# Attention over adjacency biases: a second home for the first key half, and the first query half stacked by engine copies

### Which function is being tuned?

```python
h = jnp.maximum(_layernorm(x, axis=-1), 0.0)
q, k, v = (split_heads(h @ W.T) for W in (Wq, Wk, Wv))
a = jnp.einsum('bhnd,bhmd->bhnm', q, k) * D ** -0.5 + (adj + adj)[:, None]
row_nonzero = jnp.any(a != 0, axis=-1, keepdims=True)
p = jax.nn.softmax(jnp.where(row_nonzero, a, -jnp.inf), axis=-1)
p = jnp.where(jnp.isnan(p), 0.0, p)
o = jnp.einsum('bhnm,bhmd->bhnd', p, v).transpose(0, 2, 1, 3).reshape(B, N, D)
return x + o @ Wo.T
```

### Which lines change?

The second key half of the first group is split into a home of its own, a part of `v_sb` that is not yet in use, so that its split no longer waits for the first half's store. SyncE issues both stores before it issues the stacking loads. The first query half no longer goes through DRAM: ScalarE copies its high part, VectorE its low part, from `qf` to their rows of `q_stack`, eight copies of 32 partitions by 512 columns each, placed in both engines' order behind the evacuation of the pieces 2 and 3 and ahead of that of piece 4, the second query half. The split of the second query half waits for these copies in place of a store, and the waits of later stores and splits count from one less.

```diff
-         (W_V, 0), (W_V, 1), (W_V, 2), (W_V, 3), ("piece", 2), ("piece", 3), ("piece", 4), ("piece", 5),
+         (W_V, 0), (W_V, 1), (W_V, 2), (W_V, 3), ("piece", 2), ("piece", 3), ("stack", 0), ("piece", 4), ("piece", 5),
...
+        def split_home(kind, g, i):
+
+            if (kind, g, i) == ("k", 0, 1):
+                kept = v_sb[:, 1, 0:4, :].rearrange("p c e -> p (c e)")
+                return [kept[:, part * HALF:(part + 1) * HALF].bitcast(F32R) for part in (HI, LO)]
+            return [(kf if kind == "k" else qf)[:, part, :] for part in (HI, LO)]
+
+        def first_q_stack(part):
+
+            rows = [r for r in range(ROWS4) if r // 2 == part]
+            return [(q_stack[r * HD:(r + 1) * HD, h, 0:HALF], qf[h * HD:(h + 1) * HD, part, :]) for r in rows for h in range(HPG)]
...
+            def store_first_k(half):
+
+                sp.wait_ge(s_lo, splits_before(KQZ.index(("k", half)) + 1))
+                cols = slice(half * HALF, (half + 1) * HALF)
+                if half:
+                    kept = v_sb[:, 1, 0:4, :].rearrange("p c e -> p (c e)")
+                    sp.dma_start(k_split[:, :, cols], kept.rearrange("p (s n) -> p s n", s=2)).then_inc(s_k1dr, 16)
+                else:
+                    sp.dma_start(k_split[:, :, cols], kf[:].bitcast(F32)).then_inc(s_kdr, 16)
...
-                sp.wait_ge(s_kdr, 16 * (half + 1))
+                sp.wait_ge(s_k1dr if half else s_kdr, 16)
...
             for half in range(2):
-                store_split(KQZ.index(("k", half)), "k", 0, half)
+                store_first_k(half)
+            for half in range(2):
                 for r in range(ROWS4):
                     stack_first_k(half, r)
-            store_split(KQZ.index(("q", 0)), "q", 0, 0)
-            for r in range(ROWS4):
-                stack_q(0, 0, r)
...
                 pool.wait_ge(s_evac, n + 1)
-                if kind == "k" and (g or i):
-                    pool.wait_ge(s_kdr, 16 * (g * 2 + i))
-                if kind == "q" and (g or i):
-                    pool.wait_ge(s_qdr, 16 * (g * 2 + i))
+                if kind == "k" and g:
+                    pool.wait_ge(s_kdr, 16 * (2 * g - 1 + i))
+                if (kind, g, i) == ("q", 0, 1):
+                    pool.wait_ge(s_q0hi, HALF_BLOCKS)
+                    pool.wait_ge(s_q0lo, HALF_BLOCKS)
+                if kind == "q" and g:
+                    pool.wait_ge(s_qdr, 16 * (2 * g - 1 + i))
...
-                    pe.wait_ge(s_qst[0], 16 * ROWS4 * (g + 1))
+                    if g:
+                        pe.wait_ge(s_qst[0], 16 * ROWS4 * g)
+                    else:
+                        pe.wait_ge(s_q0hi, HALF_BLOCKS)
+                        pe.wait_ge(s_q0lo, HALF_BLOCKS)
...
+                elif what == "stack":
+                    act.wait_ge(s_hi, splits_before(KQZ.index(("q", 0)) + 1))
+                    for to, kept in first_q_stack(HI):
+                        act.copy(to, kept).then_inc(s_q0hi, 1)
...
+                elif what == "stack":
+                    dve.wait_ge(s_lo, splits_before(KQZ.index(("q", 0)) + 1))
+                    for to, kept in first_q_stack(LO):
+                        dve.tensor_copy(to, kept).then_inc(s_q0lo, 1)
```

More of the change, by code:

```diff
@@ L113 @@
          ("ln", 0), ("ln", 1), ("ln", 2), ("ln", 3), ("ln", 4), ("ln", 5), ("ln", 6), ("ln", 7), ("piece", 0), ("piece", 1),
-         (W_V, 0), (W_V, 1), (W_V, 2), (W_V, 3), ("piece", 2), ("piece", 3), ("piece", 4), ("piece", 5),
+         (W_V, 0), (W_V, 1), (W_V, 2), (W_V, 3), ("piece", 2), ("piece", 3), ("stack", 0), ("piece", 4), ("piece", 5),
          (W_O, 0), (W_O, 1), (W_O, 2), (W_O, 3), ("piece", 6))
-TURNED = tuple(what for what in FIRST if what[0] != "piece")
+TURNED = tuple(what for what in FIRST if what[0] not in ("piece", "stack"))
 STORES_AT = {2: ((W_K, 1), (W_K, 0), (W_Q, 1)), 3: ((W_Q, 0),), 8: ((W_K, 2), (W_Q, 2)), 12: ((W_K, 3), (W_Q, 3))}
@@ L120 @@
 ROWS4 = P // HD
+HALF_BLOCKS = ROWS4 // 2 * HPG
 STATS, STATS_STEP = 31, 4
@@ L247, in adj_attention_block @@
         s_k0 = sem("first_k_stacked")
+        s_k1dr = sem("first_second_k_half_in_dram")
+        s_q0hi, s_q0lo = sem("first_q_hi_stacked"), sem("first_q_lo_stacked")
         s_adj = [sem("adj_loaded_0"), sem("adj_loaded_1")]
@@ L350, in stack_k @@
             def stack_k(g, r):
-                sp.wait_ge(s_kdr, 16 * 2 * (g + 1))
+                sp.wait_ge(s_kdr, 16 * (2 * g + 1))
                 if g == 1:
@@ L362, in stack_q @@
                     sp.wait_ge(s_qk, (g - 1) * UPG + (half + 1) * UPG // 2)
-                sp.wait_ge(s_qdr, 16 * (2 * g + half + 1))
+                sp.wait_ge(s_qdr, 16 * (2 * g + half))
                 sp.dma_start(q_stack[r * HD:(r + 1) * HD, :, cols].bitcast(F32),
@@ L428, in store_split @@
             def store_split(n, kind, g, i):
-                if g and kind == "q":
-                    sp.wait_ge(s_qst[i], 16 * ROWS4 * g)
+                if kind == "q" and g + i > 1:
+                    sp.wait_ge(s_qst[i], 16 * ROWS4 * (g - 1 + i))
                 elif g == 1:
@@ L599, in split @@
                 else:
-                    hi, lo = ((kf if kind == "k" else qf)[:, part, :] for part in (HI, LO))
+                    hi, lo = split_home(kind, g, i)
                     whole = raw[:, done % RAWS, :]
                 pool.wait_ge(s_evac, n + 1)
-                if kind == "k" and (g or i):
-                    pool.wait_ge(s_kdr, 16 * (g * 2 + i))
-                if kind == "q" and (g or i):
-                    pool.wait_ge(s_qdr, 16 * (g * 2 + i))
+                if kind == "k" and g:
[5 more added lines that the diff above has]
+                    pool.wait_ge(s_qdr, 16 * (2 * g - 1 + i))
                 pool.tensor_copy(hi, whole).then_inc(s_hi, 1)
@@ L810, in _ @@
                     piece(i, 0, 1, BEFORE[i][0], 0, BEFORE[i][1])
-                else:
+                elif what != "stack":
                     turn_first(TURNED.index((what, i)), what, i)
```

### Where does the old version spend its time?

The page is one execution under the profiler, slowest core; times in us unless marked ns, Lnnn a source line. Parts: engine busy times, 40 slices in busy tenths (PEclk is TensorE's granted clock), DMA queues, the critical chain, the costliest instruction groups (busy, mean ns, idle before and its releaser), DMA issues.

```text
span 2782.9 us, 60513 instructions
## 1 busy us (share of the span) xinstructions
PE 2729.9 (98%) x23360; PEld 2207.8 (79%) x23360; DVE 2153.7 (77%) x4173; ACT 1966.3 (71%) x3537; POOL 732.4 (26%) x1062
## 2 busy tenths in 40 slices
PE   6999999999999999999999999999999999999998
PEld 5787788877888788787788878887787877888776
DVE  4778878877787777777778877787777788787786
ACT  3777877777776777777767777777777777677674
POOL 3313324132231323323132221422224132241100
PEclk9999999999999999999999999999999999999999
DMA  5966566685576855768557785577755676665662
GB/s 175 292 203 185 139 173 199 184 244 171 160 200 200 245 149 167 219 187 237 160 162 202 213 235 159 154 203 229 206 163 167 202 221 201 168 188 153 195 183 70
DMA packets 270828, 526.14 MB, mean 189 GB/s; under 512 B 21456, under 2 KB 109520, under 8 KB 268496
## 3 DMA queue, kind: packets, MB, share of 16 engines
q1 hardware_dynamic: 270544, 522.28, 64.9%
HBM read 400.56 MB, written 121.63 MB: 188 GB/s over the span
## 4 chain that ended last, share of the span: by engine, by line
PE 88%; DVE 8%; DMA 2%; issue 1%; ACT 1%; SPq 0%; POOL 0%; POOLq 0%; DVEq 0%
PE ps L692 28%; PE ps L707 16%; PE ps L682 15%; PE ps L745 11%; PE ps L756 7%; PE ps L780 6%; DVE prob L918 4%; DVE probT L928 2%; PE ps L763 2%; PE ps L717 1%; DMA q_stack<-q_split 1%; PE ps L768 1%; DVE o_norm L996 1%; DMA k_stack<-k_split 0%; DVE x_res L986 0%
## 5 line engine op out<-in xcount | busy, mean ns | idle before, releaser
L918 DVE CUSTOM_DVE_ANT_0 prob<-ps,adj_sb 128x1024 f32<-128x1024 f32 x1024 | 1249.4, 1221 | 279.2 <-PE ps L682 268.9
L840 ACT ACTIVATE prob<-prob,neg_max 128x1024 f32<-128x1024 f32 x1024 | 1180.9, 1153 | 195.8 <-DVE neg_max L918 193.6
L692 PE MATMUL ps<-ident,prob 128*128 128x128 f32 x8192 | 1081.5, 274 | 16.9 <-DVE probT L928 8.9
L692 PEld LDWEIGHTS ps<-ident,prob 128*128 128x128 f32 x8192 | 944.7, 140 | 186.3 <-issue 34.7
L928 DVE COPY probT<-ps 128x512 f32<-128x512 f32 x1024 | 703.2, 687 | 301.7 <-PE ps L707 181.6
L849 ACT COPY probT<-ps 128x512 f32<-128x512 f32 x1024 | 599.0, 585 | 371.8 <-PE ps L692 274.8
L682 PE MATMUL ps<-k_stack,q_stack 128*128 128x512 f32 x2048 | 662.2, 404 | 15.4 <-DMA q_stack<-q_split 15.4
L707 PE MATMUL ps<-probT,v_sb 128*32 128x256 f32 x8192 | 468.6, 381 | 0.0
L745 PE MATMUL ps<-hT_hi,w_proj 128*128 128x512 f32 x1024 | 441.7, 435 | 0.0
L682 PEld LDWEIGHTS ps<-k_stack,q_stack 128*128 128x128 f32 x2048 | 356.7, 189 | 72.0 <-issue 15.1
L707 PEld LDWEIGHTS ps<-probT,v_sb 128*32 128x32 f32 x8192 | 253.1, 110 | 200.2 <-issue 46.3
(11 more groups left out here) (82 smaller groups left out, 1747.5 us busy)
## 6 DMA issues: line engine op xcount, KB each, us to landing
adj_sb<-in_adj SPq DMA_DIRECT2D x256, 512.0 KB, 4.4
q_stack<-q_split SPq DMA_DIRECT2D x256, 256.0 KB, 5.7
k_stack<-k_split SPq DMA_DIRECT2D x124, 512.0 KB, 8.1
k_split<-kf SPq DMA_DIRECT2D x64, 512.0 KB, 4.6
q_split<-qf SPq DMA_DIRECT2D x64, 512.0 KB, 5.7
w_proj<-w_split SPq DMA_DIRECT2D x62, 512.0 KB, 3.8
o_split<-o_hl SPq DMA_DIRECT2D x120, 256.0 KB, 6.2
x_ln<-in_x SPq DMA_DIRECT2D x116, 256.0 KB, 4.4
```

Of the source, the lines that this page charges most:

```text
L692: mm = pe.transpose(ps[:, 4 + half, c * P:(c + 1) * P], prob[:, u % DEEP, (4 * half + c) * P:(4 * half + c + 1) * P], ident[:])
L840: act.activation(prob[:, u % DEEP, :], prob[:, u % DEEP, :], ACT.Exp, bias=neg_max[:, n % 2, u % PAIR:u % PAIR + 1], scale=-1.0, accum_out ...
L918: dve.tensor_tensor_reduce(prob[:, u % DEEP, :], ps[:, 2 * (u % 2):2 * (u % 2) + 2, :].rearrange("p h m -> p (h m)"), adj_sb[:, tile % 2, ...
```

### What were the times without the change?

| | |
|---|---|
| median of 3 runs | 2784.0 us |
| profiled execution: its own time | 2784.69 us |
| profiled execution: span | 2782.9 us |
| PE (TensorE matmul) busy | 2729.9 us, 98% |
| DVE (VectorE) busy | 2153.7 us, 77% |
| ACT (ScalarE) busy | 1966.3 us, 71% |
| POOL (GpSimd) busy | 732.4 us, 26% |
| DMA | 526.14 MB, mean 189 GB/s |
| chain that ended last | PE 88%; DVE 8%; DMA 2%; issue 1%; ACT 1% |

### What happened to the run time?

The kernel needs nearly the same time, 0.36% less.

The changed kernel takes 2775.01 us (median of 7 runs, 2772.18 to 2777.07), the kernel before 2784.41 us (7 runs, 2783.13 to 2785.43). By the medians it is 9.4 us faster. The ratio is 0.9964, with a 95% interval of 0.9953 to 0.9975, which is a gain somewhere between 7.0 and 13.1 us.

What follows compares the result with a forecast made beforehand. TensorE was taken to bound the whole span (98% busy), DRAM round trips the lead-in. First scores near 46.6 instead of 57.95 us, carried to the end, gave 2784.0 - 11.3 = 2772.7 us, range 2769.5 to 2776.5.

Steps and rivals of the forecast that it cites:

- The keys' own home: Ahead of the unit loop: second key split starts near 30.4 instead of 33.0 us, its store near 32.9 instead of 35.3 us.
- Its transfers: Ahead of the unit loop: one store and two stacks, 2.5 MB from 32.9 us, take 14.6 us less one latency.
- TensorE ... is free at about 46.3 us: Before the first scores: eight copies delay the second query evacuation and TensorE's work by 1 to 1.5 us, from 45.0 us.
- The shift should reach the end: From first scores to kernel end: the loop paces itself, so the earlier start arrives whole, 2784.0 - 11.3 = 2772.7 us.
- The way to the other side: Lead-in and first group change: dearer 32-partition copies and slower transfers give back 11 us and more, 2790 us; slower: 0.02.

### Why was the prediction right, and where its sum was off?

**The main cause.** The forecast was 2772.7 us, 11.3 us faster, because the first query half's trip through DRAM stood serially ahead of the first scores (the matmuls that open the unit loop). The time was 2775.01 us against 2784.41 us, 9.4 us faster. The cause is the earlier start of the unit loop (a unit is one head's 128 rows of scores), brought by taking that trip away: the first scores moved from 58.0 to 48.5 us. Two runs show it. With the query copies alone the kernel was 8.1 us faster (0.9971, 0.9961 to 0.9981); and with the full change but sixteen further copies that held ScalarE 10.2 us, so that the third unit's scores came at 63.50 us as before (63.60 us), nothing was left of the gain (1.0003, 0.9994 to 1.0013).

**The keys' own home.** The forecast let the earlier store of the second key half, which its own home allows, count on the path. Its transfers were sized rightly: keys stacked at 46.6 us, forecast 46.5 us. But they were not what came last. With the keys as before and only the query copied, the keys were stacked at 48.9 us, and TensorE reached the first scores later still (50.3 us), without a wait for them. A longer stretch at half clock (6.8 us against 3.4 us) made it so late: with that of the full change TensorE would have come at about 48.6 us, an estimate, and the home would then be worth a few tenths of a microsecond. With the two homes alone the kernel gained 1.6 us (0.9991, 0.9982 to 1.0001). The home matters only once TensorE comes sooner: with three of ScalarE's copies moved behind its other work, TensorE waited 1.3 us for the keys.

**The step that failed: "TensorE ... is free at about 46.3 us".** It was free at 48.4 us. The copies were priced at 0.51 us, from casts of 128 partitions out of PSUM; from SBUF, on 32 partitions, they took 0.64 us each (5.11 us for eight). They held the evacuation of the second query half until 40.69 us, where it had started at 38.80 us: 1.9 us instead of 1 to 1.5. And the clock was not in the sum: behind 2.50 us of idle time TensorE ran at half clock from 43.7 to 47.1 us, about 1.7 us lost (half of 3.4 us). That is most of the miss. Moving three of the copies took both away: full clock, free at 45 us, first scores at 46.5 us.

The Trainium skill, in "TensorE: Matmul & The Clock Gate" (section "HAM oscillation — how this bites in real kernels"), says that waits between bursts of matmuls drop the array to half its rate, so that the next burst begins slow. The trace agrees in kind: 0.51 of the clock behind 2.50 us of idle time. The waits in that section's example are longer; behind 1.7 us, at the first change of the head group in the kernel before, the clock stayed full.

The Trainium skill's "VectorE: DVE Perf Modes" (section "The TRN2 errata — SBUF-src ops pay a fixed extra latency per instruction") gives ScalarE 224 + N cycles from SBUF and 172 + N from PSUM, at 1.2 GHz; for 512 columns an estimate from it is 0.61 against 0.57 us. The traces agree in direction, with a larger difference: 0.64 against 0.51 us per instruction in a row. A single cast out of PSUM took 0.59 us, near the estimate: the casts overlap in a row and the copies do not, which is 0.08 of the 0.13 us.

**A second miss that cancelled it.** The kernel before, too, began its scores at half clock, behind 12.8 us of idle time, and stayed there until about 61.5 us. That was missed as well. It cost the kernel before some 1.7 us in its first units, so that the 9.5 us at the first scores had become 11.2 us at the third unit: nearly the 11.3 us forecast, but by luck, through two errors of opposite sign.

**"The shift should reach the end".** In the mean most of it does: the sixteen further copies, which took the early start away, took the gain away with it. In a single execution it is blurred: the loop from first to last score took 2693 to 2700 us in six profiled executions of six kernels. The profiled one after the change kept its 11.2 us up to the first change of the head group, where the loop goes on to the next four heads, and lost 2.9 us there: it waited 2.9 us for the query stack (1.7 us before) and then ran 3.3 us at half clock. From there to the end it lost 0.7 us more. That the early start brought the longer wait is not shown: with the sixteen further copies the loop was not early, and the wait was 2.6 us. Whether the 1.8 us between 11.2 and the measured 9.4 us are this scatter or a small price of the change stays open; the interval (7.0 to 13.1 us) holds both.

**The way to the other side,** copies that cost far more and a first group change that gives the gain back, came only in small part: the copies cost 0.13 us each more than priced, and the group change took 2.9 us in the profiled execution.

### What carries over to other kernels?

In a serial lead-in, find what comes last after the change, not only before it: here the end moved from a DMA landing to TensorE, behind ScalarE's in-order copies, and half of the change bought almost nothing. Engine copies in place of a DRAM round trip were cheap here (5.1 us of ScalarE for a trip of 14.3 us), but their place in the engine's order decided whom they held up, and the idle TensorE cost again in clock. To tell whether an early gain arrives, put the delay back by itself: a dose larger than the scatter answers in one experiment what a gain of 2 us can't.

### What was not expected of the hardware?

- Idle times of TensorE of nearly the same length had slow stretches of very different length behind them. With the change, 2.50 us of idle time were followed by 3.4 us at half clock, and 2.9 us at the first group change by about 3.3 us; with the query copies alone, 2.9 us were followed by about 6.8 us. Behind 1.7 us, at the first group change before, there was none. The longer stretch alone moved the first scores of the query copies alone by some 1.6 us.
- Copies of 32 partitions by 512 columns within SBUF took 0.64 us on ScalarE and 0.45 us on VectorE (3.58 us for eight).
- A store of 512 KB took 3.4 us when it went out ahead of the stacking loads (the second key store after the change), and 9.68 us behind eight of them (the query store with the two key homes alone).
